# A decoder layer on eight cores: steps of one head pair, cross unit and FFN tile become steps of two

### Which function is being tuned?

```python
# self attention: 16 heads of 64, no mask
q, k, v = (einsum('bsd,hpd->bhsp', x, w) + b for each of q, k, v)
attn = softmax(einsum('bhqp,bhkp->bhqk', q, k) / sqrt(64))
x = layernorm(x + concat(attn @ v) @ l_w.T + l_b)
# cross attention on ctx_1024: 16 heads of 16, 4 shared key/value heads
scores = (q @ k_rep) * 0.25 + time_bias_weight * log1p(abs(ct[:, None] - ct[None, :])) + (1 - mask) * -1e9
x = layernorm(x + (softmax(scores) @ v_rep) @ Wo)
# feed-forward part, then 5 spiking steps
h = square(relu(x @ W_fc.T))            # 1024 wide
y = h @ W_proj.T
repeat 5 times:
    mem = 0.9 * mem + y - (mem > 1);  spk = mem > 1
x = layernorm(x + sum(spk) / 5)
```

### Which lines change?

Two head pairs, two cross units and two FFN tiles make one step. Scores of self attention now fill both score banks, contexts fill the whole of bank HC, and a hidden pair fills bank HC (or Y1 for some of the last groups). `h_sb` holds one pair where it held two tiles, `h_hi` and `h_lo` hold two pairs; `vn` has one buffer for two head pairs, and x2 has three buffers. All v projections use bank QK, odd q/k projections bank PT, and weight transposes PT or QK. The loop of 61 steps is replaced by written-out sequences of calls for each engine. The order of the weight pieces changes, and the DMA scratch size is set to 1024. Core of the diff:

```diff
-STEPS = 8
+STEPS = 4
-        S1_COLS, S2_COLS = slice(0, T), slice(T, 2 * T)
-        H_COLS, CX_COLS = slice(0, T), slice(T, 2 * T)
...
-        h_hi, h_lo = sb("h_hi", [2, T], F32R), sb("h_lo", [2, T], F32R)
+        h_hi, h_lo = sb("h_hi", [2, 2, T], F32R), sb("h_lo", [2, 2, T], F32R)
...
-        def v_bank(n):
-            return Y2 if n in V_EARLY else QK
+        def weights_bank(j):
+            return ("PT", PT) if j % 2 or j < UNITS * (GROUPS - 1) else ("QK", QK)
+
+        def hidden_bank(c):
+            return ("HC", HC) if c % 2 or c < STEPS * (GROUPS - 2) else ("Y1", Y1)
...
-            def scores_self(i):
-                pe.wait_ge(qk_evac, i + 1)
-                use_bank("SS", exp1, i + 1)
-                for b in range(G):
-                    tok = slice(b * P, (b + 1) * P)
-                    for hh in range(2):
-                        rows = slice(hh * HD, (hh + 1) * HD)
-                        last = pe.matmul(SS[:, hh, tok], k_sb[rows, i % 2, tok], q_sb[rows, i % 2, tok],
-                                         start=True, stop=True)
+            def scores_self(d):
+                pe.wait_ge(qk_evac, 2 * d + 2)
+                use_bank("SS", exp1, d + 1)
+                for s in range(2):
+                    for b in range(G):
+                        tok = slice(b * P, (b + 1) * P)
+                        for hh in range(2):
+                            rows = slice(hh * HD, (hh + 1) * HD)
+                            last = pe.matmul(SS[:, hh, s * T + b * P:s * T + (b + 1) * P], k_sb[rows, s, tok],
+                                             q_sb[rows, s, tok], start=True, stop=True)
                 last.then_inc(s1_mm, 1)
...
-            for n in range(ALL_STEPS):
-                turn(scores_self, n, 1)
-                turn(queries, n, 10, STEPS)
-                turn(context_self, n, 2)
-                turn(ffn_down, n, 23)
...
+            qk_proj(0); qk_proj(1); v_proj(0); scores_self(0); qk_proj(2); qk_proj(3); v_proj(1); qk_proj(4)
+            scores_self(1); context_self(0); v_proj(2); qk_proj(5); qk_proj(6); scores_self(2); context_self(1)
...
+            heads_out(3, 1); ffn_down(10); ffn_down(11); x2_transposed(3); ffn_up(12); ffn_up(13); ffn_down(12)
+            ffn_up(14); ffn_down(13); ffn_up(15); ffn_down(14); ffn_down(15)
...
-            def relu(k):
-                act.wait_ge(h_mm, k + 1)
-                act.wait_ge(h_ready, past(k - 1))
-                act.activation(h_sb[:, k % 2, :], HC[:, H_COLS], ACT.Relu).then_inc(h_relu, 1)
+            def relu(c):
+                act.wait_ge(h_mm, c + 1)
+                act.wait_ge(h_ready, c)
+                act.activation(flat(h_sb), hidden_bank(c)[1][:, :], ACT.Relu).then_inc(h_relu, 1)
...
-            def h_rest(k):
-                pool.wait_ge(h_part, k + 1)
-                pool.wait_ge(y_mm, past(k - 1))
-                pool.tensor_tensor(h_lo[:, k % 2, :], h_sb[:, k % 2, :], h_hi[:, k % 2, :].bitcast(F32), ALU.subtract)\
+            def h_rest(c):
+                pool.wait_ge(h_part, c + 1)
+                pool.wait_ge(y_mm, past(c - 1))
+                pool.tensor_tensor(h_lo[:, c % 2], h_sb[:, :, :], h_hi[:, c % 2].bitcast(F32), ALU.subtract)\
                     .then_inc(h_ready, 1)
```

More of the change, by code:

```diff
@@ L46 @@
 LARGEST = float(np.finfo(np.float32).max)
-assert PAIRS == UNITS == FT == STEPS and DC == G == 2 and KV * REP * XD == D
-N = GROUPS * STEPS
-ALL_STEPS = 61
+assert PAIRS == UNITS == FT == 2 * STEPS and VU == STEPS and DC == G == 2 and KV * REP * XD == D
+X2_BUFS = 3
 WARM_UP, WARM_GAP = 12, 8
@@ L64, in past @@
     return max(value, 0)
[L67 to L78, removed]
 def decoder_layer(nc, first, x, xT, cT, consts, mask, weights, v_b, side, out):
@@ L130, in decoder_layer @@
         v_sb = sb("v_sb", [2, G, D])
-        negmax1, sums1, rsum1 = (sb(n, [2, 2 * G]) for n in ("negmax1", "sums1", "rsum1"))
+        negmax1, sums1, rsum1 = (sb(n, [2, 2, G]) for n in ("negmax1", "sums1", "rsum1"))
         e_sb = sb("e_sb", [2, 2, G, P])
-        vn = sb("vn", [2, G, P])
+        vn = sb("vn", [G, D])
         ctx_hi, ctx_lo = sb("ctx_hi", [2, T], F32R), sb("ctx_lo", [2, T], F32R)
@@ L214, in decoder_layer @@
         USE = [SLOT[:i].count(s) for i, s in enumerate(SLOT)]
+        EARLY_FREE = max(i for i, slot in enumerate(SLOT) if slot < len(EARLY)) + 1
         raw_loaded = [sem(f"raw_loaded{i}") for i in range(len(RAW))]
@@ L345, in v_proj @@
                     pe.wait_ge(xl_ready, g + 1)
-                use_bank("Y2" if n in V_EARLY else "QK", v_evac, n + 1)
+                use_bank("QK", v_evac, d + 1)
                 for b in range(G):
                     tok = slice(b * P, (b + 1) * P)
-                    last = product3(v_bank(n)[:, b * D:(b + 1) * D],
+                    last = product3(QK[:, b * D:(b + 1) * D],
                                     [lambda c: x_hi[:, c, tok], lambda c: x_lo[:, c, tok]],
@@ L365, in context_self @@
[L365 to L372, removed]
+            def scores_self(d):
[8 more added lines that the diff above has]
+                                             q_sb[rows, s, tok], start=True, stop=True)
+                last.then_inc(s1_mm, 1)
@@ new lines, in context_self @@
+            def context_self(d):
+                pe.wait_ge(vn_ready, d + 1)
+                use_bank("HC", cx_evac, d + 1)
+                for s in range(2):
+                    for b in range(G):
+                        for hh in range(2):
+                            rows, head = slice(hh * HD, (hh + 1) * HD), 2 * s + hh
+                            last = pe.matmul(HC[rows, s * T + b * P:s * T + (b + 1) * P],
+                                             vn[:, b, head * HD:(head + 1) * HD], e_sb[:, s, hh, b, :],
+                                             start=True, stop=True)
@@ L373, in context_self, with attn_out @@
                 last.then_inc(cx_mm, 1)
-            def attn_out(i):
-                g, s = divmod(i, STEPS)
-                pe.wait_ge(cx_evac, i + 1)
+            def attn_out(d):
+                g, dd = divmod(d, STEPS)
+                pe.wait_ge(cx_evac, d + 1)
                 if g == 0:
-                    pe.wait_ge(w_split, piece_count(f"lw{s // 2}"))
-                if s == 0:
+                    pe.wait_ge(w_split, piece_count(f"lw{dd}"))
+                if dd == 0:
                     pe.wait_ge(x1t_evac, past(g))
[L382 to L385, removed]
+                for s in (2 * dd, 2 * dd + 1):
+                    for b in range(G):
+                        last = add_product3(Y1[:, b * D:(b + 1) * D],
+                                            [c[:, s % 2, b * P:(b + 1) * P] for c in (ctx_hi, ctx_lo)],
+                                            [lw_hi[:, s, :], lw_lo[:, s, :]], s == 0 and b == 0, s == PAIRS - 1)
@@ L432, in queries, with scores_x @@
                 last.then_inc(q2_mm, 1)
[L434 to L438, removed]
+            def scores_x(e):
+                g, r = divmod(e, STEPS)
+                b, jp = divmod(r, 2)
+                if r == 0:
                     pe.wait_ge(q2_evac, g + 1)
                     pe.wait_ge(kz_evac, g + 1)
[L441 to L447, removed]
+                use_bank("SS", s2_read, 2 * e + 2)
+                tok = slice(b * P, (b + 1) * P)
+                for t in range(2):
+                    for kvl in range(2):
+                        rows = slice(kvl * HD + jp * 2 * XD, kvl * HD + (jp + 1) * 2 * XD)
+                        last = add_product3(SS[:, kvl, t * T:(t + 1) * T], [q[rows, t, tok] for q in (q2_hi, q2_lo)],
+                                            [k[rows, :, t, tok] for k in (kz_hi, kz_lo)], True, True,
+                                            tile_position=(rows.start, 0))
                 last.then_inc(s2_mm, 1)
@@ L451, in weights_T @@
                 pe.wait_ge(pn_ready, j + 1)
-                use_bank("PT", pt_evac, j + 1)
+                name, bank = weights_bank(j)
+                use_bank(name, pt_evac, j + 1)
                 for h in range(REP):
-                    last = pe.transpose(PT[:, h * P:(h + 1) * P], p_sb[:, j % 2, h, :], ident_sb[:, :])
+                    last = pe.transpose(bank[:, h * P:(h + 1) * P], p_sb[:, j % 2, h, :], ident_sb[:, :])
                 last.then_inc(pt_mm, 1)
             def weighted_values(m):
-                g, r = divmod(m, UNITS // 2)
+                g, r = divmod(m, STEPS)
                 b, jp = divmod(r, 2)
@@ L501, in ffn_down @@
-            def ffn_down(k):
-                g, f = divmod(k, FT)
-                pe.wait_ge(h_ready, k + 1)
+                    pe.wait_ge(w_split, piece_count(f"fc{r}"))
+                name, bank = hidden_bank(c)
+                if name == "Y1":
+                    pe.wait_ge(x1t_evac, GROUPS)
+                use_bank(name, h_relu, c + 1)
+                for f in (2 * r, 2 * r + 1):
```

(180 more changed lines are left out.)

179 lines of the change are left out of this document (112 added, 67 removed).

### Where does the old version spend its time?

The page is one execution under the profiler, slowest core; times in us unless marked ns, Lnnn a source line. Parts: engine busy times, 40 slices in busy tenths (PEclk is TensorE's granted clock), DMA queues, the critical chain, the costliest instruction groups (busy, mean ns, idle before and its releaser), DMA issues.

```text
span 325.7 us, 6896 instructions; the slowest of 8 cores (323.8 to 325.7 us)
## 1 busy us (share of the span) xinstructions
PE 283.4 (87%) x2344; PEld 241.5 (74%) x2344; DVE 204.2 (63%) x665; ACT 211.9 (65%) x810; POOL 92.8 (28%) x113
## 2 busy tenths in 40 slices
PE   8599989699999799999998999999989898877610
PEld 7499878588788678889895889897768666766500
DVE  2445666663454744764458437568879699858676
ACT  4749885678887675987865759768567877332200
POOL 1112152022253211125603222242514355223300
PEclk9969999999999999999999999999999999968955
DMA  7985430300000040000002000000000000000000
GB/s 199 297 269 138 127 91 25 98 2 2 0 8 12 3 97 2 1 2 2 18 2 64 2 0 3 2 1 2 1 2 32 3 0 3 32 0 3 32 0 32
DMA packets 6802, 13.10 MB, mean 40 GB/s; under 512 B 752, under 2 KB 1264, under 8 KB 6768
## 3 DMA queue, kind: packets, MB, share of 16 engines
q1 hardware_dynamic: 6768, 12.67, 13.6%
HBM read 11.61 MB, written 1.05 MB: 39 GB/s over the span
## 4 chain that ended last, share of the span: by engine, by line
PE 58%; DVE 22%; issue 7%; ACT 6%; DMA 3%; POOL 2%; SPq 1%; POOLq 0%; DVEq 0%; ACTq 0%
PE bank_qk L300 15%; PE bank_y L305 10%; PE bank_scores L361 5%; PE bank_hc L371 5%; PE bank_scores L305 4%; PE bank_hc L300 4%; PE bank_y L300 3%; DVE p_sb L814 3%; PE bank_pt L454 3%; DMA p_sb<-in_weights 3%; PE bank_qk L430 2%; DVE charge L853 2%; DVE bn L713 2%; DVE x L734 2%; DVE mem L861 2%
## 5 line engine op out<-in xcount | busy, mean ns | idle before, releaser
L626 ACT ACTIVATE p_sb<-p_sb,negmax 128x128 f32<-128x128 f32 x128 | 49.7, 393 | 7.7 <-DVE negmax L814 7.4
L960 POOL TENSOR_TENSOR h_lo<-h_sb,h_hi 128x256 fp32r<-128x256 f32 x32 | 25.5, 795 | 94.0 <-ACT h_hi L655 94.0
L930 POOL TENSOR_TENSOR vn<-v_sb,rsum 128x256 f32<-128x256 f32 x32 | 22.4, 700 | 86.6 <-DVE rsum L757 86.6
L576 ACT ACTIVATE e_sb<-bank_scores,negmax 128x128 f32<-128x128 f32 x128 | 45.6, 376 | 1.5 <-DVE negmax L751 1.3
L814 DVE CUSTOM_DVE_ANT_0 p_sb<-bank_scores,tbias 128x128 f32<-128x128 f32 x128 | 29.4, 285 | 24.9 <-PE bank_scores L305 21.0
L953 POOL TENSOR_TENSOR p_sb<-p_sb,rsum 128x512 f32<-128x512 f32 x32 | 33.9, 1060 | 3.4 <-DVE rsum L822 2.3
L751 DVE TENSOR_REDUCE negmax<-bank_scores 128x4 f32<-128x512 f32 x32 | 22.0, 688 | 10.7 <-PE bank_scores L361 10.5
L361 PE MATMUL bank_scores<-q_sb,k_sb 64*128 64x128 f32 x256 | 23.4, 302 | 4.7 <-ACT k_sb L567 4.0
L576 ACT ACTIVATION_READ_ACCUMULATOR e_sb<-bank_scores,negmax 128x1 f32 x128 | 27.4, 214 | 0.0
L305 PE MATMUL bank_y<-wpj_hi,h_lo 128*128 128x256 f32 x64 | 22.1, 346 | 5.9 <-POOL h_lo L960 5.8
L300 PE MATMUL bank_qk<-x_hi,wqk_lo 128*128 128x256 f32 x112 | 25.3, 307 | 2.1 <-DVE q_lo L804 1.0
(11 more groups left out here) (168 smaller groups left out, 809.3 us busy)
## 6 DMA issues: line engine op xcount, KB each, us to landing
pT<-in_weights SPq DMA_DIRECT2D x5, 256.0 KB, 5.7
c_raw<-in_cT SPq DMA_DIRECT2D x4, 256.0 KB, 3.3
x<-in_weights SPq DMA_DIRECT2D x4, 256.0 KB, 7.5
x_res<-in_x SPq DMA_DIRECT2D x4, 256.0 KB, 3.1
out<-mem SPq DMA_DIRECT2D x4, 256.0 KB, 2.0
y_sb<-in_weights SPq DMA_DIRECT2D x3, 256.0 KB, 3.7
side_sb<-in_side SPq DMA_DIRECT2D x1, 768.0 KB, 12.0
first_sb<-in_xT SPq DMA_DIRECT2D x3, 256.0 KB, 4.5
```

Of the source, the lines that this page charges most:

```text
L576: last = act.activation(e_sb[:, i % 2, hh, b, :], SS[:, hh, b * P:(b + 1) * P], ACT.Exp, bias=negmax1[:, i % 2, n:n + 1], accum_out=sums1[ ...
L626: last = act.activation(p_sb[:, j % 2, h, :], p_sb[:, j % 2, h, :], ACT.Exp, scale=-1.0, bias=negmax2[:, j % 2, h:h + 1], accum_out=sums2[ ...
L930: pool.tensor_tensor(vn[:, i % 2, :, :].rearrange("p b (h d) -> p b h d", h=2), v_sb[:, i // 2 % 2, :, i % 2 * P:(i % 2 + 1) * P].rearrang ...
L960: pool.tensor_tensor(h_lo[:, k % 2, :], h_sb[:, k % 2, :], h_hi[:, k % 2, :].bitcast(F32), ALU.subtract)\
```

### How long did it take before?

| what | value |
|---|---|
| time, median of 3 runs | 327.42 us (326.32 to 327.62) |
| profiled execution, own time | 327.71 us |
| its span on core 6, the slowest | 325.7 us |
| spans of all cores | 323.8 to 325.7 us |
| TensorE matmuls busy | 283.4 us (87%), 2344 matmuls |
| VectorE busy | 204.2 us (63%), 665 instructions |
| ScalarE busy | 211.9 us (65%), 810 instructions |
| GpSimd busy | 92.8 us (28%), 113 instructions |
| TensorE's longest waits, sums | GpSimd's h_lo 5.8 us, VectorE's x 4.8 us, ScalarE's k_sb 4.0 us |
| TensorE busy from 290 us to the end | 14.87 of 36 us, mean granted clock 0.69 |

### What happened to the run time?

The edit saved 6.8% of the run time.

| what | before | after |
|---|---|---|
| time, median | 327.03 us (326.32 to 327.62, 4 runs) | 304.78 us (303.47 to 306.08, 4 runs) |
| ratio | | 0.932 (95% interval 0.927 to 0.937) |
| profiled execution: span, core | 325.7 us, core 6 | 303.4 us, core 7 |
| TensorE matmuls busy | 283.4 us | 266.7 us |
| stretches of equal tiling on TensorE | 187 | 102 |

A forecast was written before the change was run, and what follows sets the result against it. The prediction took TensorE to bound the middle of the kernel, but not its end. Its terms summed as 327.4 - 7 (tiling) - 6 (tail) - 1 (waits) = 313.4 us; it predicted 314 us, range 304 to 326 us.

The forecast's parts named there:

- Tiling on the bounding engine: On TensorE, changes between tiled and full matmuls fall from 160 to about 88, at some 0.1 us each: 7 us less.
- The tail: Last group's eight FFN tiles, taken two at a time in four cycles, go from 23.1 to about 17 us: 6 us less.
- Wider evictions, taken as nothing: Fewer, wider evictions relieve ScalarE and VectorE; nothing was taken for that, since these engines are not the bound.
- One microsecond from filled waits: In the middle of the kernel, the new order may fill some waits: 1 us less.
- The strongest way to the other side: Buffers held for whole pairs and a coarser sequence idle TensorE 1 us more in each of 16 pair steps: about 330 us.

### Why the prediction held, and which of its terms were mis-sized

The main cause is the number of changes of tiling on TensorE, between matmuls on the whole array and matmuls on a part of it. The trace has 187 stretches of equal tiling before and 102 after; with the same matmuls, TensorE's time in tiled runs falls by 10.5 us and in untiled stretches by 6.9 us, of 21.9 us between its first and its last matmul. About 2 of these 17 us are the clock, as less of the work ran at half of it. Two experiments price a change. Cutting 32 doubled runs around a single matmul, nothing added, brought 13.0 us back (317.75 us against 304.78). With 43 two-column matmuls added, the kernel took 320.29 us where these were tiled and 310.19 where they were not: 0.117 us for each of 86 changes. The whole 22.3 us is not tiling: the 85 fewer changes are worth about 10 us by the two-column matmuls and up to 17 us by the cut's 13.0 us for 64 stretches.

The measured 304.78 us lie in the range of 304 to 326 us by 0.8 us, and the gain is 1.7 times the 13.4 us of the sum. The mechanism held; that the time stayed inside is owed to the width of the range.

- **Tiling on the bounding engine: right in kind, mis-sized.** The prediction took 7 us: 72 fewer changes at 0.1 us. There are 85 fewer, and a change costs 0.12 to 0.20 us. The 0.1 us was read from the slow slot behind a tiled run alone (a slot is the time from a matmul's start to the next start). That slot is not the tiling's alone: behind the untiled two-column matmul the next pair took 0.33 us too, where others take 0.24. The last untiled matmul ahead of a run is also slow (0.21 us against 0.12), and the run itself has a fixed 0.15 to 0.20 us: a self run of 0.645 us does not become 1.29 us when doubled but 1.092. The Trainium skill's page TensorEngine Tiling (Array Packing), section Key Properties, says that changing the tiling mode drains TensorE; the trace fits that, as even a two-column matmul took 0.31 us when tiled and 0.14 us when not.
- **The tail: mis-sized the other way.** The prediction took 6 us for the last group's feed-forward part, with cycles of 3.5 us for two tiles. It fell from 23.1 to 19.0 us, 4.1 us, and some of that is the clock, as the part before held about 7 us at half of it and the part after 3.4 us. The first down projections of the four pairs start 4.3, 3.4 and 3.4 us apart, so the cycle held for two of three. The first stands 6.1 us behind the first up projection, since TensorE ran at half the clock for part of that (0.43 us for a pair of matmuls at 271 us, against 0.23 to 0.24) and then waited 1.5 us for the hidden pair. GpSimd's subtraction takes 1.405 us on average, not the 1.14 read from another operation of that width; the trace of before had a subtraction of that width on GpSimd, of 1.27 us. The steps of the prediction's cycle add up to 3.0 us, where it has 3.1.
- **Wider evictions, taken as nothing: too little.** Cut back into narrow ones the kernel took 308.37 us, 3.6 us more.
- **One microsecond from filled waits: too little, and in another place.** All waits of TensorE together fell by 4.6 us, those of the tail included. While the weights arrive its idle time fell from 9.0 to 3.4 us: q/k projections of two head pairs and a v projection now stand ahead of the first scores, and the waits of the self scores for the keys fell from 4.0 to 0.7 us. TensorE was granted the full clock there (1.00 against 0.95 in the first 72 us); before, it fell to half behind a wait of 3.1 us. From 72 to 250 us TensorE waited 2.4 us more. What part of this belongs to the new order of the weight pieces was not tried.
- **The strongest way to the other side did not come in this order.** The prediction named more idle time from coarser steps, 16 us of it, and the waits fell. Moving 32 tiled runs behind the next task, with everything else kept, gave about 345 us, 40 us more: TensorE's waits rose from 20.1 to 48.0 us. In that order the doubled steps did not pay.

By the sum 313.4 us came out and 304.8 was measured; the price of a change of tiling is the largest miss, 10 to 17 us in place of 7. The gains named here overlap, as the tail's waits are among all waits, and do not add up to 22.3. How the 4.6 us of waits divide among order, banks and evictions stays open.

### What carries over to other kernels?

Count the stretches of equal tiling on TensorE, and price one by comparing a run with a run of twice the work, with the slots on both sides of it included; the slow slot behind a run is only part of the price, and an untiled twin shows whether it belongs to the tiling at all. Compare runs at the same granted clock. Where TensorE is the bound, as here, longer runs of tiled matmuls can pay even with the same work, if their results are not made later. To test such a cost, interrupt the run by one matmul: an experiment that moves whole tasks measures the order instead.

### What did the runs show of the hardware?

At full clock a self run of 8 records holds TensorE for 0.645 us and one of 16 for 1.092 us (medians), a fixed part of 0.20 us; the other two doubled kinds show 0.15 and 0.20 us. A two-column matmul costs 0.31 us tiled against 0.14 us untiled, and the pair of full matmuls ahead of it 0.1 us more; the pair behind is slow in both cases, 0.34 and 0.33 us against 0.24. Being one task late in 32 places cost more (40 us) than all 64 extra changes of tiling (13 us), which was not expected.
